# Self-attention's q and k projected once and stacked by matmul, the second cross-attention's negative maxima added by matmul, the last MLP's high parts first, with two accumulators

## Chip, cores and metric

One Trainium2 chip, all 8 cores, each with its own half of the rows of one of four sequences. The metric is the device time of the slowest core in microseconds (us).

## What is computed

Two transformer blocks on x (4 x 512 x 256) with a context (4 x 64 x 192), 16 heads of 16 columns. The reference, cut:

```python
# block 0, float weights
x = x + softmax(q(LN(x)) @ k(LN(ctx)).T / 4) @ v(LN(ctx)) @ Wproj + bproj     # xa
x = x + gelu_erf(LN(x) @ W1 + b1) @ W2 + b2                                   # mlp0, down0
# block 1, each weight rounded to 256 levels between its min and max
x = cross_attn(LN(x), LN(x), q1, k1, v1, o1) + x                              # sa
x = cross_attn(LN(x), ctx, q2, k2, v2, o2) + x                                # xb
h, gate = split(LN(x) @ ff1 + b)                                              # mlp1
x = (h * gelu(gate)) @ ff2 + b + x                                            # down1
```

## The kernel before

A core has two halves (b = 0, 1) of 256 rows: its own and the other core's of the same sequence. It computes block 0 for both, because self-attention needs keys and values of all 512 rows, and from self-attention on only its own. A half is two tiles of 128 rows. The stages follow each other as a1, xa (first cross-attention), a3, mlp0/down0, b1, sa, b2, xb (second cross-attention), b3, mlp1/down1; a1, a3, b1, b2 and b3 are norms. Stages xb, b2 and b3 go tile by tile.

Every step has a name such as `max:sa:0:1:0` (a prime marks b = 1 in the lists), and `SEQUENCE` gives for each engine the full order of its steps, written out. An engine works through its list strictly; a step waits on semaphores for its inputs, and on TensorE for the release of its PSUM bank or pair of banks (8 banks, `claim`). `order()` chooses the banks, and puts in matmuls of the identity (`warm`, line 1079) where its estimates leave TensorE a gap. SyncE issues the loads in the order `FIRST`.

A norm has these steps: `ln` (VectorE statistics, then GpSimd's power, lines 1599 to 1601 and 961 to 964), `lz` (normalise, 1613), `lt` (transposes, 1128, then gain and bias on ScalarE and VectorE, 1404 and 1619), and where the next product takes high and low parts, `lh` (high, 1412 and 1632) and `ll` (low, 1626). `lb` adds the bias rows to the residual on GpSimd (992).

Weights of block 1: `stats` (VectorE reductions, 1761 and 1763) find max and min of each; `ext`, `spread` and `scal` turn them into scales, part of it on GpSimd (1031 to 1062, `coefs` at 1050); `level` (ScalarE, 1468) and `int` (GpSimd, 1013) write the integers in rounds of 512 columns. mlp0's weights are split in `whi` (ScalarE, 1368) and `wlo` (GpSimd, 1000), its hidden units in `hhi` and `hlo` (GpSimd, 1006).

Products in high and low parts run as fp32r matmuls (one record each in the trace); full-float matmuls leave two records, transposes one.

Self-attention takes scores in tiles of 64 rows: for one head, rows hold its 16 columns four times over, in high and low parts, so that one product gives high times high and both crossed terms, and some rows for the negative maximum. To fill these stacks before the change, `wide` copies q1 and k1 so that each head's columns stand four times, a product (line 1069) gives the repeated q and k for four heads (`q:sa:j`, `k:sa:j`: 8 matmuls into one bank), ScalarE writes a first pass (1422) and VectorE adds the low part (1639). `max:sa` are score products (1174) with VectorE's maximum (1652); `neg:sa` (1672 to 1674, transposes 1197) and `nstack` (1476, 1682) bring the maxima into q's stack; `exp:sa` (1215, ScalarE's Exp 1491) and `val:sa` (1253) follow, the latter in four column tiles of 32. `out1` (1278, 1707, 1709), `out2` (1287) and `out3` (1069, residual 1721 or 1723) normalise and project.

The cross-attentions have `max` (1187, 1658), `neg` (1693, 1205, 1441) and `nlow` (1701) for the maxima in high and low parts, `kq` (1240) for transposed scores, `exp` (1228, a small matmul on `sel` that adds the maxima to kq's bank), `val` (1268). In mlp1, each of 8 steps has 8 matmuls, high and low in turn; ScalarE's gelu (1519), VectorE's product with the gate (1743), the high and low of the hidden units (1524, 1748) and `down1` (1343) follow, into one bank for both tiles of rows; `acc1` (1737) adds both to the residual and SyncE stores (942).

## Time and profile before

| | |
|---|---|
| median of 3 runs | 154.89 us (154.7 to 157.11) |
| profiled execution | span 153.6 us on the slowest core, 151.5 us on the fastest; median of the runs less this span 1.3 us |
| TensorE, VectorE, ScalarE, GpSimd busy | 144.6, 114.7, 97.7, 69.7 us |
| warm matmuls among TensorE's | 25.9 us |
| granted TensorE clock | 1.00 on all cores |

The profile is of one execution, and its times are those of the slowest core. A matmul's time overlaps its neighbour's, so what a group of matmuls costs is read from the starts or from the chain of work that ended last, and not from the mean of one. The profiled execution has no time of its own beside the span; the runs' median lies 1.3 us above.

### The profile page before, as it was taken

To read this page: it belongs to the slowest core of one execution; us is meant where nothing else is said; L and a number is where in the kernel's file an instruction comes from. 1 tells how busy PE (TensorE), PEld (TensorE's weight loads), DVE (VectorE), ACT (ScalarE), POOL (GpSimd) and SP (SyncE) were. 2 spreads that over 40 slices of the span, in tenths; PEclk is the share of its full clock that TensorE was granted. 3 is DMA by queue.
4 is the path that set the end of the run, shared out by engine and by line. 5 is a ranking of instruction groups with operands and counts; after the bars stand their busy time and mean duration, and the time that the engine had idled before them with its cause. 6 is when DMAs were issued, how large, how long until landed. Compare 5 with 4: busy or idle time off the path is not lost.

```text
span 153.6 us, 3563 instructions; the slowest of 8 cores (151.5 to 153.6 us)
## 1 busy us (share of the span) xinstructions
PE 144.6 (94%) x1288; PEld 121.0 (79%) x1288; DVE 114.7 (75%) x259; ACT 97.7 (64%) x185; POOL 69.7 (45%) x132
## 2 busy tenths in 40 slices
PE   5999989999999998999899989999999999999990
PEld 5988666877889997899788876565588878889990
DVE  5767869999999998969998998871056752771772
ACT  3031259971786759999996999999811266433850
POOL 7402425494598989966777800000003860127000
PEclk9999999999999999999999999999999999999999
DMA  5899999970000000000000000000000000000002
GB/s 140 187 284 287 292 321 324 362 280 11 2 2 4 0 0 4 0 0 4 2 0 0 4 0 0 2 4 0 4 0 0 0 4 0 0 4 0 4 0 70
DMA packets 2769, 10.00 MB, mean 65 GB/s; under 512 B 448, under 2 KB 768, under 8 KB 2112
## 3 DMA queue, kind: packets, MB, share of 16 engines
q1 hardware_dynamic: 2672, 9.73, 20.8%
q8 instruction: 11, 0.18, 0.5%
q14 instruction: 6, 0.05, 0.1%
q10 hardware_dynamic: 80, 0.05, 0.1%
HBM read 9.51 MB, written 0.26 MB: 64 GB/s over the span
## 4 chain that ended last, share of the span: by engine, by line
PE 63%; POOL 11%; DMA 10%; DVE 7%; issue 3%; SPq 2%; ACT 1%; POOLq 0%; DVEq 0%
PE banks L1069 20%; DMA raw<-in_w_dram 10%; PE banks L1079 6%; PE banks L1253 5%; POOL hid_lo L1006 5%; PE banks L1215 4%; PE banks L1174 4%; PE banks L1240 4%; PE banks L1319 3%; PE banks L1187 3%; PE banks L1343 3%; PE banks L1268 2%; PE banks L1128 2%; PE banks L1278 2%; PE banks L1287 2%
## 5 line engine op out<-in xcount | busy, mean ns | idle before, releaser
L1079 PE MATMUL banks<-ident 128*128 128x128 f32 x162 | 25.9, 303 | 1.6 <-POOL ident L950 1.6
L1079 PEld LDWEIGHTS banks<-ident 128*128 128x128 f32 x162 | 22.9, 212 | 3.5 <-POOL ident L950 1.6
L961 POOL TENSOR_SCALAR vareps<-meanvar 128x2 f32<-128x2 f32 (+1 forms) x10 | 2.0, 197 | 43.1 <-DVE meanvar L1601 42.8
L1652 DVE TENSOR_REDUCE negmax_of<-banks 128x4 f32<-128x1024 f32 x16 | 19.1, 1220 | 0.5 <-PE banks L1174 0.4
L992 POOL TENSOR_TENSOR xs<-xs,rows 128x256 f32<-128x256 f32 x16 | 11.6, 742 | 13.1 <-DVE lo_b L1626 4.6
L1491 ACT ACTIVATE probs<-banks 128x1024 f32<-128x1024 f32 x16 | 15.6, 1028 | 0.4 <-PE banks L1215 0.2
L1763 DVE TENSOR_REDUCE ext<-raw 128x1 f32<-128x512 f32 (+1 forms) x20 | 13.2, 671 | 1.5 <-DMA raw<-in_w_dram 1.5
L1000 POOL TENSOR_TENSOR w_lo<-w,w_hi 128x512 fp32r<-128x512 f32 x8 | 10.1, 1276 | 6.7 <-ACT w_hi L1368 6.7
L1761 DVE TENSOR_REDUCE ext<-raw 128x1 f32<-128x512 f32 (+1 forms) x20 | 12.9, 669 | 0.0
L1006 POOL TENSOR_TENSOR hid_lo<-hid,hid_hi 128x256 fp32r<-128x256 f32 x16 | 11.5, 749 | 0.0
L1468 ACT ACTIVATE lev_kv<-raw,qs 128x512 int16<-128x512 f32 x12 | 8.4, 720 | 2.3 <-POOL qs L1062 2.3
L1013 POOL TENSOR_SCALAR ints<-lev_kv,qs 128x512 fp32r<-128x512 int16 x12 | 9.2, 770 | 0.8 <-ACT lev_kv L1468 0.8
L1319 PE MATMUL banks<-w_hi,hid_hi 128*128 128x256 f32 x32 | 9.4, 294 | 0.0
L1069 PE MATMUL banks<-hi_a,w_hi 128*128 128x256 f32 x32 | 9.0, 281 | 0.0
L1253 PE MATMUL banks<-probs,vx 128*32 128x256 f32 x128 | 9.0, 387 | 0.0
L1319 PE MATMUL banks<-w_lo,hid_hi 128*128 128x256 f32 x32 | 8.9, 280 | 0.0
L1319 PE MATMUL banks<-w_hi,hid_lo 128*128 128x256 f32 x32 | 8.9, 279 | 0.0
L1069 PE MATMUL banks<-lo_a,w_hi 128*128 128x256 f32 x32 | 8.9, 277 | 0.0
L1069 PE MATMUL banks<-hi_a,w_lo 128*128 128x256 f32 x32 | 8.9, 277 | 0.0
L1507 ACT ACTIVATE hid<-banks,vec 128x256 f32<-128x256 f32 x16 | 7.2, 473 | 2.3 <-PE banks L1069 2.0
L1404 ACT ACTIVATE full_b<-banks,vec 128x256 f32<-128x256 f32 (+1 forms) x8 | 3.9, 508 | 7.4 <-PE banks L1128 7.4
L1069 PE MATMUL banks<-hi_b,wide_k 128*128 128x256 f32 x32 | 8.2, 292 | 0.0
(222 smaller groups left out, 422.8 us busy)
## 6 DMA issues: line engine op xcount, KB each, us to landing
raw<-in_w_dram SPq DMA_DIRECT2D x3, 1024.0 KB, 22.5
raw<-in_w_dram SPq DMA_DIRECT2D x4, 512.0 KB, 15.6
w<-in_w_dram SPq DMA_DIRECT2D x2, 1024.0 KB, 17.1
rows<-in_rows_dram SPq DMA_DIRECT2D x1, 640.0 KB, 12.8
xs<-in_x_dram SPq DMA_DIRECT2D x2, 256.0 KB, 5.0
w<-in_w_dram SPq DMA_DIRECT2D x2, 256.0 KB, 6.7
w<-in_w_dram SPq DMA_DIRECT2D x2, 192.0 KB, 6.4
out_dram<-xs SPq DMA_DIRECT2D x2, 128.0 KB, 2.0
```

The lines of the kernel that those rows point to most:

```text
L992: nc.gpsimd.tensor_tensor(xs[:, T * b + t, :], xs[:, T * b + t, :], rows[:, r, :], ALU.add).then_inc(S(f"biased{b}"), 1)
L1000: nc.gpsimd.tensor_tensor(w_lo[:, o:o + ROUND], raw, w_hi[:, o:o + ROUND].bitcast(F32), ALU.subtract).then_inc(S("w_split"), 1)
L1006: nc.gpsimd.tensor_tensor(hid0_lo[b][:, m, :], hid0[b][:, m, :], hid0_hi[b][:, m, :].bitcast(F32), ALU.subtract).then_inc(S("hid0_lo"), 1)
L1013: nc.gpsimd.tensor_scalar(ints1[:, o:o + ROUND], levels(int(rest[0])), qs[:, 4, i:i + 1], qs[:, 3, i:i + 1], ALU.min, ALU.max).then_inc(S( ...
L1069: last = nc.tensor.matmul(out_, lhs, rhs, start=(i == 0), stop=(i == len(pairs) - 1))
L1079: nc.tensor.matmul(o[:, 0:WARM_N], ident[:], ident[:, 0:WARM_N], start=True, stop=True)
L1253: mm = nc.tensor.matmul(bank(pv)[VW * j:VW * j + VW, 0:Q], vx[:, kt, h * VS:h * VS + VW], probs[:, (KT * qd + kt) % NP, j % 2 * 2 + j // 2 ...
L1319: mm = nc.tensor.matmul(o[:, t * D:t * D + D], lhs, rhs, start=(m == 0 and t == 0 and i == 0), stop=(m == M - 1 and i == 2), skip_group_ch ...
L1491: nc.scalar.activation(dst, o, ACT.Exp, scale=SCALE).then_inc(release(key), 1)
L1652: nc.vector.tensor_reduce(negmax_of[:, g, t, 4 * qd:4 * qd + 4].rearrange("p (h par) -> p par h", par=2), o.rearrange("p par (h k) -> p pa ...
L1761: nc.vector.tensor_reduce(ext[0:p_, c_max:c_max + 1], raw, AX.X, ALU.max).then_inc(S(which), 1)
L1763: nc.vector.tensor_reduce(ext[0:p_, c_min:c_min + 1], raw, AX.X, ALU.min, negate=True).then_inc(S(which), 1)
```

## The change

- q1 and k1 are projected without repetition: `q:sa:f` and `k:sa:f` (f = 0, 1) are 4 matmuls of 128x256 each. ScalarE writes the high part, VectorE the low part, and `stk:q:j`, `stk:k:j` stack them for four heads by 4 matmuls of 32 rows with a matrix of zeros and ones (`pick`), into a pair of banks that ScalarE copies out. `wide` and `coefs` go.
- `neg:sa` has 2 transposes in place of 4; `nstack` multiplies and adds for each of two heads (4 small copies in place of 2 on ScalarE for the first quad).
- xb: `neg`, `nlow` and the products on `sel` go. kq of four heads fills a pair of banks, and `exp:xb:m:c` adds the maxima by 8 full-float matmuls, each with one column of maxima broadcast to 64 columns as weights and `ident` as the moving side, in column tiles of 64. One Exp of 512 columns takes the place of two of 256.
- mlp1: the four matmuls on high parts (`mhi`) need only `lh`; those on low parts follow. down1 adds into a bank for each tile of rows, and each has its own last sum and store.
- `stats` reduce 1024 columns in one instruction (for the small weights two of 512 each), 20 in place of 40.
- The loads of w1 and w2 stand ahead of the bias rows and of all of block 1's weights.
- All four lists are new. In xa, out3 of b = 0 stands ahead of val of b = 1, and no `stats` ahead of the second half's `neg`. q:sa:0, k:sa:0 and k:sa:1 stand ahead of down0:5'. In xb both tiles' `lt` stand ahead of `q:xb`. Levels 8 to 19 stand behind self-attention's first exponentials, most of them in xb, as do the integers; `int:17` is ahead of `ln:b3:0`, and `table:tanh` behind the last `lh:b3`.
- `hid1`, b3's tiles and the new parts have other places in SBUF; the planner has other estimates, and so other numbers of warm matmuls.

```diff
-STAT = 512
+STAT = 1024
...
+SWEPT = [(n, n + 2) for n in range(0, QSMALL, 2)] + [(n, n + 1) for n in range(QSMALL, NCH)]
+SWEEPS = (len([n for n, z in SWEPT if z <= QSMALL]), len([n for n, z in SWEPT if z > QSMALL]))
...
-FIRST = ("x0", "vec", "ctx", "q", "k0", "v0", "x1", "proj", "w1_2", "rows", "w1_0", "w2", "w1_3", "w1", "w1_1",
-         "w1_6", "w1_4", "w1_5")
+FIRST = ("x0", "vec", "ctx", "q", "k0", "v0", "x1", "proj", "w1", "w2", "rows", "w1_0", "w1_1", "w1_3", "w1_2",
+         "w1_4", "w1_5", "w1_6")
...
-                        pe.wait_ge(S(f"{wn}_wide"), F)
-                        for i in range(2):
-                            pairs = []
-                            for kt in range(F):
-                                w = wide[wn][:, kt, 2 * int(rest[1]) + i, :]
-                                pairs += [(w, hi_t["b1", b][:, kt, :]), (w, lo_t["b1", b][:, kt, :])]
-                            mm = product(o[:, i * Q:i * Q + Q], pairs)
+                        wait_weights(pe, wn)
+                        pairs = []
+                        for kt in range(F):
+                            w = weight(wn, kt, int(rest[1]) * 128, 128, whole=False)
...
+                elif name == "stk":
+
+                    kind, j = rest[0], int(rest[1])
+                    pe.wait_ge(S("section_set"), set_tiles)
+                    drained(pe, (f"{kind}:sa:{j // 2}", b))
+                    o = claim(pe, key)
+                    for i, of in enumerate((hi_part, lo_part)):
+                        for r in range(2):
+                            a = 64 * (j % 2) + 32 * r
+                            mm = nc.tensor.matmul(o[:, r, 0:Q], pick[a:a + 32, "qk".index(kind), i, :],
+                                                  of[kind, b][a:a + 32, j // 2, :], start=(i == 0), stop=(i == 1),
+                                                  tile_position=(a, 0))
                     mm.then_inc(done(key), 1)
...
-                    for h2 in range(2):
-                        for t in range(T):
-                            mm = nc.tensor.transpose(o[:, h2 * Q + t * 128:h2 * Q + t * 128 + 128],
-                                                     neg_cols[:, qd, t, h2, :].bitcast(F32), ident[:])
+                    for t in range(T):
...
+                elif name == "exp" and rest[0] == "xb":
+
+                    m, c = int(rest[1]), int(rest[2])
+                    for t in sets("xb")[c]:
+                        drained(pe, (f"max:xb:{m}:{t}", b))
+                    o = bank(key)
+                    for i in range(2):
+                        for r in range(2):
+                            for n, t in enumerate(sets("xb")[c]):
+                                a = (i * len(sets("xb")[c]) + n) * 128
+                                for hl in range(2):
+                                    h = 8 * r + 4 * m + 2 * i + hl
+                                    mm = nc.tensor.matmul(o[NK * hl:NK * hl + NK, r, a:a + 128],
+                                                          negmax["xb", b][:, t, h:h + 1].broadcast_to([128, NK]), ident[:],
+                                                          start=False, stop=True, tile_position=(0, NK * hl),
+                                                          skip_group_check=True)
+                    mm.then_inc(done(key), 1)
+                elif name == "kq" and rest[0] == "xb":
+
+                    m, c = int(rest[1]), int(rest[2])
+                    drained(pe, (f"q:xb:{c}", b))
+                    drained(pe, ("ck:xb", 0))
+                    o = claim(pe, (f"exp:xb:{m}:{c}", b))
+                    c_, n = columns("xb", c)
+                    for i in range(2):
+                        for r in range(2):
+                            p_ = slice(64 * r, 64 * r + 64)
+                            nc.tensor.matmul(o[:, r, i * n:i * n + n], kcb["xb"][p_, m, 2 * i:2 * i + 2, :].rearrange("p h k -> p (h k)"),
+                                             qx["xb", b][p_, m, c_], start=(i == 0), stop=False, tile_position=(64 * r, 0),
+                                             skip_group_check=True)
                 elif name == "exp":
...
-                elif name == "mlp1":
+                elif name in ("mhi", "mlp1"):
+
                     m = int(rest[0])
                     wait_weights(pe, "ff1")
-                    pe.wait_ge(S("lo_t_b30"), F * len(sets("b3")))
-                    o = claim(pe, key)
+                    if name == "mhi":
+                        for e in (ACT_, DVE_):
+                            pe.wait_ge(S(f"hi_b30_{e}"), len(sets("b3")))
+                        o, of = claim(pe, (f"mlp1:{m}", b)), hi_t["b3", 0]
+                    else:
+                        pe.wait_ge(S("lo_t_b30"), F * len(sets("b3")))
+                        o, of = bank(key), lo_t["b3", 0]
                     for i, a in enumerate((HID, 0)):
-                        pairs = []
                         for kt in range(F):
-                            w = weight("ff1", kt, a + m * 128, 128, whole=False)
-                            pairs += [(w, hi_t["b3", 0][:, kt, :]), (w, lo_t["b3", 0][:, kt, :])]
-                        mm = product(o[:, i * Q:i * Q + Q], pairs)
-                    mm.then_inc(done(key), 1)
+                            mm = nc.tensor.matmul(o[:, i * Q:i * Q + Q], weight("ff1", kt, a + m * 128, 128, whole=False),
+                                                  of[:, kt, :], start=(name == "mhi" and i == 0 and kt == 0),
+                                                  stop=(name == "mlp1" and kt == F - 1), skip_group_check=True)
+                    if name == "mlp1":
+                        mm.then_inc(done(key), 1)
                 elif name == "down1":
...
-                    acc = ("acc1", 0)
+                    m, t = int(rest[0]), int(rest[1])
+                    acc = (f"acc1:{t}", 0)
                     o = claim(pe, acc) if m == 0 else bank(acc)
                     wait_weights(pe, "ff2")
                     pe.wait_ge(S("hid_lo"), hid_index[(f"hid:{m}", 0)] + 1)
-                    for t in range(T):
-                        for i, part in enumerate((hid1_hi, hid1_lo)):
-                            mm = nc.tensor.matmul(o[:, t * D:t * D + D], part[:, m, t * 128:t * 128 + 128],
-                                                  weight("ff2", m, 0, D, whole=False), start=(m == 0 and t == 0 and i == 0),
-                                                  stop=(m == M - 1 and i == 1), skip_group_check=True)
+                    for i, part in enumerate((hid1_hi, hid1_lo)):
+                        mm = nc.tensor.matmul(o[:, 0:D], part[:, m, t * 128:t * 128 + 128],
+                                              weight("ff2", m, 0, D, whole=False), start=(m == 0 and i == 0),
+                                              stop=(m == M - 1 and i == 1))
...
-                        bias, scale = (units[:, 1, 1:2], coefs[:, 0:1]) if name == "q" else (units[:, 0, 1:2], units[:, 0, 0:1])
-                        nc.scalar.activation(stacked(name, int(rest[1]), b), o.rearrange("p (h n) -> p h n", h=2),
-                                             ACT.Identity, bias=bias, scale=scale).then_inc(S(f"{name}_first{b}"), 1)
+                            ins = nc.scalar.mul(hi_, o[:, 0:Q], prods[:, 0:1])
+                        else:
+                            ins = nc.scalar.copy(hi_, o[:, 0:Q])
+                        ins.then_inc(S(f"{name}_hi{b}"), 1)
                     elif inst == "xa":
                         c_, w = columns(inst, rest[1])
...
+                elif name == "stk":
+                    kind, j = rest[0], int(rest[1])
+                    o = filled(act, key)
+                    if kind == "q":
+                        ins = nc.scalar.copy(stacked(kind, j, b), o[:, :, 0:Q])
+                    else:
+                        act.wait_ge(S("section_set"), set_tiles)
+                        ins = nc.scalar.activation(stacked(kind, j, b), o[:, :, 0:Q], ACT.Identity, bias=ones_k[:, 0:1])
+                    ins.then_inc(release(key), 1)
...
-                        dve.wait_ge(S(f"{name}_first{b}"), first_index[key])
-                        s_ = stacked(name, int(rest[1]), b)
-                        nc.vector.scalar_tensor_tensor(out=s_, in0=o.rearrange("p (h n) -> p h n", h=2),
-                                                       scalar=coefs[:, 1:2] if name == "q" else units[:, 0, 2:3], in1=s_,
-                                                       op0=ALU.mult, op1=ALU.add).then_inc(release(key), 1)
+                        dve.wait_ge(S(f"{name}_hi{b}"), first_index[key])
+                        f = int(rest[1])
+                        hi_, lo_ = hi_part[name, b][:, f, :].bitcast(F32), lo_part[name, b][:, f, :]
+                        if name == "q":
+                            ins = nc.vector.scalar_tensor_tensor(out=lo_, in0=o[:, 0:Q], scalar=prods[:, 0:1], in1=hi_,
+                                                                 op0=ALU.mult, op1=ALU.subtract)
+                        else:
+                            ins = nc.vector.tensor_tensor(lo_, o[:, 0:Q], hi_, ALU.subtract)
...
-                    s_ = q_stack[:, 2 * qd:2 * qd + 2, :]
-                    nc.vector.tensor_tensor(s_, o.rearrange("p (h n) -> p h n", h=2), s_, ALU.add).then_inc(release(key), 1)
+                    for h2 in range(2):
+                        s_ = q_stack[:, 2 * qd + h2, :]
+                        ins = nc.vector.scalar_tensor_tensor(out=s_, in0=o[:, 0:Q], scalar=head_rows[:, h2:h2 + 1], in1=s_,
+                                                             op0=ALU.mult, op1=ALU.add)
+                    ins.then_inc(release(key), 1)
```

The lists around self-attention and xb, after the change:

```
PE:  ... lt:b1:0 down0:0' down0:1' down0:2' down0:3' down0:4' q:sa:0 k:sa:0 k:sa:1 down0:5' down0:6' down0:7' q:sa:1
     stk:q:0 stk:k:0 stk:q:1 ext:1 stk:k:3 stk:k:1 max:sa:0:0:0 max:sa:0:0:1 v:sa lt:b1:0' stk:q:2 max:sa:0:1:0
     max:sa:0:1:1 stk:q:3 spread:1 stk:k:2 k:sa:0' k:sa:1' max:sa:0:3:0 ck:xb max:sa:0:2:1 stk:k:0' ...
     lt:b2:0 lt:b2:1 q:xb:0 q:xb:1 max:xb:0:0 kq:xb:0:0 max:xb:0:1 max:xb:1:1 exp:xb:0:0 kq:xb:0:1 max:xb:1:0
     kq:xb:1:1 kq:xb:1:0 exp:xb:1:1 exp:xb:1:0 exp:xb:0:1 val:xb:1:0 val:xb:0:0 val:xb:1:1 val:xb:0:1 ...
DVE: ... acc0:0' acc0:1' ln:b1:0' ln:b1:1' q:sa:1 ext:1 lz:b1:0' max:sa:0:0:0 max:sa:0:0:1 max:sa:0:1:0 ll:b1:0:0'
     ll:b1:0:1' max:sa:0:1:1 scal:1:0 k:sa:0' max:sa:0:3:0 k:sa:1' max:sa:0:2:1 max:sa:0:2:0 max:sa:1:0:1
     max:sa:1:0:0 scal:1:2 neg:sa:0 ck:xb ...
```

## Rows read from the trace of the kernel before

**Rows 1.** Windows: stage, length, each engine's busy us, PEclk, DMA share, GB/s.
```profile
11.10:33.90 22.80, 22.17 (x203) 16.28 (x203) 19.54 (x42) 13.60 (x28) 10.77 (x12) 1.00 0.98 315
...
40.40:66.10 25.70, 24.58 (x205) 23.77 (x205) 24.02 (x50) 20.33 (x46) 23.22 (x48) 1.00 0.01 2
66.10:91.60 25.50, 24.42 (x191) 21.21 (x189) 23.61 (x38) 23.09 (x38) 16.45 (x33) 1.00 0.01 2
91.60:110.90 19.30, 19.30 (x232) 11.26 (x231) 10.83 (x19) 18.14 (x22) 0.00 (x0) 1.00 0.01 2
110.90:138.20 27.30, 26.75 (x270) 22.89 (x270) 16.25 (x48) 10.55 (x29) 8.95 (x16) 1.00 0.01 1
138.20:150.10 11.90, 11.86 (x98) 11.62 (x96) 6.41 (x16) 6.63 (x16) 2.94 (x4) 1.00 0.01 1
```

**Rows 2.** Windows of line 1079 alone, the warm matmuls: PE, then its weight loads.
```profile
66.10:91.60 25.50, 3.02 (x14) 2.02 (x14) 1.00 0.01 2
91.60:110.90 19.30, 1.30 (x8) 0.90 (x7) 1.00 0.01 2
110.90:138.20 27.30, 10.72 (x76) 9.57 (x76) 1.00 0.01 1
```

**Rows 3.** Timeline, 17 to 37 us: start, us, engine, instruction, idle ahead.
```profile
17.29 2.77 POOL L992 TENSOR_TENSOR xs<-xs,rows 128x256 f32<-128x256 f32 x4 [4.52 <-DMA rows<-in_rows_dram]
20.16 0.69 DVE L1763 TENSOR_REDUCE ext<-raw 128x1 f32<-128x512 f32 x1 [1.51 <-DMA raw<-in_w_dram]
21.29 0.50 PE L1228 MATMUL banks<-neg_t_xa,sel 64*128 64x256 f32 x4 [0.63 <-DVE neg_t_xa L1701]
34.99 1.73 PE L1079 MATMUL banks<-ident 128*128 128x128 f32 x14
```

**Rows 4.** The chain of waits in order of time: start, us, what, number.
```profile
66.14 6.72 PE banks L1069 x56
...
93.00 0.43 PE banks L1215 x4
...
93.85 0.67 PE banks L1215 x8
...
108.17 2.73 PE banks L1253 x48
...
136.75 1.56 PE banks L1079 x14
```

**Rows 5.** Timeline of GpSimd and TensorE in the first MLP.
```profile
41.61 1.30 POOL L1000 TENSOR_TENSOR w_lo<-w,w_hi 128x512 fp32r<-128x512 f32 x1
53.30 0.46 POOL L1050 TENSOR_TENSOR coefs<-units,prods 128x1 f32<-128x1 f32 x2
60.27 0.66 PE L1128 MATMUL banks<-ident,rowz_b 128*128 128x128 f32 x4 [0.69 <-DVE rowz_b L1613]
```

**Rows 6.** Timeline of VectorE and ScalarE ahead of the first exponential.
```profile
88.82 0.17 DVE L1672 TENSOR_TENSOR negmax_sa<-negmax_of 128x8 f32<-128x8 f32 x1 [0.19 <-DVE negmax_of L1652]
89.86 1.40 DVE L1639 SCALAR_TENSOR_TENSOR k_stack<-banks,units,k_stack 128x512 fp32r<-128x512 f32 x2
85.27 1.32 ACT L1468 ACTIVATE lev_proj<-raw,qs 128x512 int16<-128x512 f32 x2
91.62 0.50 PE L1215 MATMUL banks<-q_stack,k_stack 64*128 64x256 f32 x4
```

**Rows 7.** Costliest groups of ScalarE, 91.6 to 110.9 us: busy, mean ns.
```profile
L1491 ACT ACTIVATE probs<-banks 128x1024 f32<-128x1024 f32 x16 | 15.6, 1028 | 0.4 <-PE banks L1215 0.2
```

**Rows 8.** Timeline of VectorE in the second cross-attention, first tile.
```profile
122.22 0.19 DVE L1693 TENSOR_REDUCE neghl_xb<-negmax_xb 128x32 f32<-128x32 f32 x1
123.37 0.35 DVE L1701 SCALAR_TENSOR_TENSOR neg_t_xb<-banks,lower,neg_t_xb 128x128 fp32r<-128x128 f32 x1 [0.45 <-ACT neg_t_xb L1441]
```

**Rows 9.** Timeline of ScalarE and VectorE around the last MLP.
```profile
140.65 1.48 ACT L1519 ACTIVATE hid<-banks,vec,qs 128x256 f32<-128x256 f32 x3 [3.05 <-POOL ints L1013]
150.17 0.88 DVE L1737 SCALAR_TENSOR_TENSOR xs<-banks,prods,xs 128x256 f32<-128x256 f32 x2 [1.40 <-PE banks L1343]
```

376 lines of the change are left out of this document (209 added, 167 removed).

## The prediction, made before the changed kernel was run

> **What bounds the kernel now.** I read the cores first (151.5 to 153.6 us, granted clock 1.00), then the span cut into stages, then the chain that ended last, and last the timelines of each engine. The page's sum says that TensorE is busy for 94% of the span, but that is no proof that it does needed work: the kernel fills its waits with matmuls on the identity (warm matmuls, line 1079). The stages [rows 1] with the warm matmuls taken out [rows 2] give the real picture. From 40.4 to 110.9 us TensorE is nearly full of needed work, with VectorE beside it (24.0 of 25.7 us, then 23.6 of 25.5 us) up to 91.6 us, and ScalarE beside it (18.1 of 19.3 us) after that. From 110.9 to 138.2 us it is different: some 10 of 27.3 us are warm matmuls, so that stage is a chain of short steps, and only a shorter chain helps. From 138.2 to 150.1 us (last MLP) TensorE is the bound. After it stands a tail of 3.5 us for the last sums and the store.
>
> The sum is made on the profiled span, 153.6 us; the median of the runs, 154.89 us, is 1.3 us above it, and I carry these 1.3 us unchanged.
>
> **Start to the first MLP (0 to 40.4 us).** VectorE waits 1.51 us in its queue for weights that are needed only for the statistics, with the low part of the negative maxima (line 1701) queued behind [rows 3]. TensorE, which waits for that part, stood idle for 0.63 us only, as it had other work. The new order has no statistic there. What is saved is 0.6 us. The larger edit: out3 of the first half goes ahead of the second half's val. Before, out3 was the last of the two, VectorE's residual and norm of the first half stood ahead of out1 of the second, and TensorE filled in 14 records of warm matmuls, 1.73 us, up to 36.9 us [rows 3]. Now the norm runs beside val (1.0 us), and the statistics between them are fewer. I take 1.1 us. The statistics themselves: 40 sweeps of 512 columns become 20 of 1024, the same columns with half of the starts; that is beside other work and off VectorE's waits, so nothing here (it would show in the first MLP, where VectorE is 24.0 of 25.7 us busy [rows 1]). The first MLP's weights arrive earlier, and the rows of biases later, with 1.5 MB more ahead of them: 5 us at the 315 GB/s of that stage [rows 1]. GpSimd got them at 17.3 us [rows 3] and they are wanted only after out3, over ten us further on, so nothing. Term: -1.7 us, ends 0 and -2.5.
>
> **First MLP (40.4 to 66.1 us).** It holds 32 groups of six matmuls. 56 equal ones in a row took 6.72 us, 0.12 each [rows 4], so at most 23 us of 25.7; the rest is transposes and gaps, as the 0.69 us before the transposes of b1 [rows 5]. That gap hangs on GpSimd, 23.2 of 25.7 us busy [rows 1], which has the lows of the hidden units, the scalars and the norm's power in one queue. From it go one split of a weight (1.3 us, now ahead of the MLP) and two small steps for coefs (0.2 us each, with as much again around each) [rows 5]. GpSimd's list up to that norm becomes 2 us shorter, then acc0 of the first half decides, and TensorE is the bound. Term: -1.4 us, ends 0 and -2.2.
>
> **Projections of self-attention, up to its first exponential (66.1 to 91.6 us).** Removed on TensorE: 12 groups of eight matmuls, 12 x 8 x 0.12 = 11.5 us. Added: 6 groups of four, 2.9 us, and 12 stacking steps (stk) of four matmuls of 32 rows. No row has 32 rows. The nearest are the score groups of four with 64 rows in pairs: 0.43 us when alone, 0.67 us for two groups of the same kind in a row, so 0.24 each and 0.2 for the change of kind [rows 4]. I take 0.24 and eight changes of kind, 4.5 us; the ends are 12 x 0.12 = 1.4 us (all four at once) and 12 x 0.48 = 5.8 us (none at once, each a change). So TensorE loses 4.1 us of work. On ScalarE four copies of 1,024 columns to the wide weights go, 12 first passes of 512 columns become 6 of 256 and 12 stacking copies of 512, and some nine of the level passes (512 columns, a step of 0.61 us [rows 6]) move behind the exponentials; so its list is not longer. On VectorE 12 passes of 512 columns at a step of 0.66 us [rows 6] become 6 of 256 columns, a little over half of it each, 0.36 us.
>
> VectorE sets the end of this stage. Its list from the last down0 (66.1) to the first quad's negative maxima (88.8 [rows 6]) took 22.7 us. Nine long passes (5.9 us) leave it, three short ones (1.1 us) stay behind that point, one maximum less stands ahead (1.15 us), and I allow 0.4 us for a new wait on ll, which sits behind ScalarE's five stk copies. That is 17.1 us. But three projections are now ahead of the last down0, which puts it 1.44 us later. From the maxima to the first exponential it was 2.8 us, with a level pass and v in ScalarE's way; without them and with four small copies for two, 2.0 us. Together 22.7 + 2.8 = 25.5 against 1.44 + 17.1 + 2.0 = 20.6. Term: -4.9 us. If ScalarE falls behind because each stk waits for a pair of banks, half of it is left; the ends are -2 and -6.
>
> **Exponentials (91.6 to 110.9 us).** 16 passes with a mean of 1.03 us, of which the next one covers 0.1 [rows 7], plus three levels; only one level stays here, 1.2 us less. TensorE was full as well: its warm matmuls, 1.3 us, can go, and neg:sa has two transposes in place of four, each one record of 0.11 us like those of the warm run [rows 4], so 0.22 us less in each of three. The multiply-add that follows it is two halves in place of one on VectorE, which has 8 us free here [rows 1]. Both engines allow -1.4 us; ends -0.5 and -2.
>
> **Second cross-attention, up to the last MLP (110.9 to 138.2 us).** Removed, once for each of two tiles: the reduction to hi and lo, a transpose, ScalarE's copy, VectorE's correction, in a chain from 122.2 to 123.7 us [rows 8], so 1.5 us a tile of pure waiting, and eight small matmuls on sel. Added: for each of four exp:xb eight matmuls of 128 columns in full float, in pairs of column tiles of 64. A full-float matmul of 128 columns is two records: 14 records took 1.56 us, 0.22 a matmul [rows 4]. Eight are 1.78 us alone, 0.89 in full pairs. The nearest row for column tiles is self-attention's val, four tiles of 32 columns: 24 matmuls of 256 columns in 48 records took 2.73 us, 0.11 each, where one alone would be 0.44. So column tiles over all 128 rows do overlap, and I take 0.9 us, or 1.1 with the change of kind; in all 4 x 0.9 = 3.6 against 1.3 us for what goes. The order changes too: both norms now stand ahead of q, so the first maximum starts 1.5 us later, while the second tile's is 1 us earlier. On the old clock q starts at about 118.9, when both tiles' VectorE half of lt is through. From there TensorE has, at 0.22 us for each 128 full-float columns and half or an eighth of it where tiles share the array, q 1.8 us, four max 1.8, kq 1.8, exp 3.6, val 0.9, out1 to out3 3.1, nine changes of kind 1.8, and about 1.2 us of waits (max on q's copies, out1 on val's, out3 on out2's): 16.0 us, to 134.9, against 133.6. That is 1.3 us longer, with hardly a warm matmul left. Then the last norm takes what it did, and three level passes stand in ScalarE's and GpSimd's queues ahead of it (ln:b3 is behind int:17), for which I add 0.4 us. Against this the high parts start before ll is done, 0.6 us earlier. Term: +1.1 us; ends -1.5 and +4.7.
>
> The Trainium skill (TensorE: Matmul & The Clock Gate, "The mechanism") says that a weight load overlaps running matmuls only where the row group differs, and column tiles share all rows. By that, the pairs would not overlap and the term would be 3.5 us worse. The trace's val rows, 0.11 us a matmul, speak against it.
>
> **Last MLP and tail (138.2 to 153.6 us).** The same 64 and 32 matmuls, 11.8 us. The gelu's table now loads after the last lh and no longer in the stage before, but before, ScalarE waited 3.05 us, at the end for integers [rows 9], so its first gelu comes hardly later after the start of the products than it did; eight banks cover that, and TensorE stays the bound. With two accumulators one final sum runs beside the last matmuls: of 0.88 us on VectorE one step of 0.44 goes [rows 9]; the last store's issue and flight stay. Term: -0.4 us.
>
> **Sum:** -1.7 - 1.4 - 4.9 - 1.4 + 1.1 - 0.4 = -8.7; 153.6 - 8.7 = 144.9 us span, 146.2 us of time. All the good ends together give 140.3, which needs every one; a little over half of the way is 142.8, which I take as the low end.
>
> **Rivals.** (1) The column pairs do not overlap, or their weight loads don't: exp:xb takes 1.8 us in place of 0.9. 146.2 + 3.5 = 149.7. For it: no row has pairs of 64 columns; against: val. (2) The gain of self-attention is lost to ScalarE and banks: stk has a copy of its own in the way of every maximum, and takes pairs of banks. 146.2 + 2.5 to 4.5, about 149.7; if TensorE's ordered list waits as well in the first MLP (integers of q1 and k1 arrive late), up to 152, which is no measurable change. For it: before, the two steps for stacking shared one bank fill; against: ScalarE loses wide and the levels. (3) Slower than before: the granted clock falls from 1.00 to 0.5, which no row shows [rows 1]. Self-attention loses 11.5 us of full-array matmuls and gets row tiles and waits. Once fallen, the needed 12 us in the last MLP take 24, or the 15 us around the projections take some 12 more: 146.2 + 12 = 158. It decides when more than 9 us of TensorE work falls into the slow level. Against it: the warm matmuls, 2 to 10 us a stage [rows 2], are placed where gaps are. (4) The change does what it says but the reordered fill is worse in front, +2: inside the first case's range.
>
> **Chances.** Forecast 0.66, (1) 0.10, (2) 0.18, (3) 0.06. The range: 142.8 at the low end, and 150.3 at the high end, which takes in (1) and the greater part of (2). Two per cent, 3.1 us, is about what a measurement of this kernel can tell from no change. Faster by over 2% (under 151.8): 0.87; within: 0.08; slower: 0.05.
>
> **What would show it.** In the changed profile: first matmul of the first MLP near 38.7 us; TensorE's first group of exp:sa near 83.6; last val near 101.5; a stk step of 0.24 to 0.45 us; exp:xb at 0.9 to 1.1 us, and no long warm run between q and out3; the stage from the last val to the first high part 28 to 29 us; the last MLP 11.8 us without a gap; one final sum, not two, after the last matmul. The prediction is wrong if exp:xb takes near 1.8, if VectorE waits for stk copies, or if the clock is under 1.00 anywhere behind the start.

## The result, and the profile after

The changed kernel stands at 0.973 of the kernel before, 95% interval 0.969 to 0.978, so some 151.1 us against 155.25. The forecast was 146.2 us and its range ended at 150.3: the sign was right, the size twice too large. This ratio leaves out 17 of the change's 20 executions, because in each of those one to three single cores read a mean TensorE clock under 0.98. The median of all 20 is 156.8 us (150.5 to 160.1), against 155.25 (154.6 to 157.5) for the kernel before. Over all executions the change is thus no gain at all, and the runs below show that the lost clock belongs to the change: in 52 further executions of the kernel before, made beside these runs, none of 416 core spans reads under 0.98 (five read 0.988 or 0.989, the others 0.994 or more).

The 160 spans of cores in these 20 executions, sorted by their mean granted clock:

| clock | cores | median span, us |
|---|---|---|
| 0.995 and more | 90 | 147.2 |
| 0.98 to 0.995 | 42 | 148.5 |
| 0.95 to 0.98 | 11 | 151.5 |
| 0.93 to 0.95 | 13 | 154.6 |
| under 0.93 | 4 | 156.2 |

A mean clock of 0.934 over a span of 154.6 us is, as an estimate, some 20 us at half clock. In 14 of the 20 executions at least one core read 0.934 or less, and these took 156.2 to 160.1 us.

The profiled execution took 151.29 us, its span is 149.3. First its cores (span, mean granted clock):

```profile
core 1: 149.3 us, clock 0.989
core 2: 148.0 us, clock 0.999
...
core 4: 147.8 us, clock 0.986
...
core 7: 148.6 us, clock 0.989
```

Core 2 in the stages of [rows 1], cut at the same events (first matmul of the first MLP, last down0, first exp:sa, last val, first high part, last down1):

```profile
38.20:66.10 27.90, 26.50 (x216) 25.73 (x217) 26.07 (x42) 19.39 (x47) 25.52 (x47) 1.00 0.01 1
66.10:85.60 19.50, 18.03 (x151) 13.60 (x149) 17.81 (x33) 16.13 (x31) 9.37 (x26) 1.00 0.00 1
85.60:103.60 18.00, 17.12 (x219) 9.91 (x219) 10.25 (x21) 16.79 (x20) 0.76 (x1) 1.00 0.01 2
103.60:132.30 28.70, 27.31 (x310) 23.67 (x307) 14.53 (x42) 13.57 (x31) 11.30 (x19) 1.00 0.01 2
132.30:144.60 12.30, 11.99 (x98) 11.61 (x96) 8.10 (x20) 9.36 (x20) 4.52 (x6) 1.00 0.00 0
```

Against [rows 1]: the first MLP with the moved projections is 27.9 us where 25.7 stood, the rest of the projections 19.5 for 25.5, the exponentials 18.0 for 19.3, the second cross-attention 28.7 for 27.3, the last MLP 12.3 for 11.9. Cores 1, 4 and 7 took 21.0 us in the second of these stages, for this reason (TensorE alone, core 1, then core 2; columns are busy us with records, clock, DMA):

```profile
66.00:69.00 3.00, 2.58 (x29) 1.00 0.00 0
69.00:72.00 3.00, 3.00 (x28) 1.00 0.00 0
72.00:75.00 3.00, 2.52 (x21) 0.94 0.03 5
75.00:78.00 3.00, 3.00 (x15) 0.50 0.00 0
78.00:81.00 3.00, 3.00 (x26) 0.99 0.00 0
```

```profile
69.00:72.00 3.00, 3.00 (x28) 1.00 0.00 0
72.00:75.00 3.00, 2.53 (x22) 1.00 0.00 0
75.00:78.00 3.00, 3.00 (x27) 1.00 0.02 5
```

Core 1's TensorE runs 3.4 us at 0.50, the 1.2 GHz level, from 74.6 us on, and core 2, with the same work and the same waits ahead, does not. Ahead of the fall lay this, on core 1 (the eight products of v:sa and four transposes had ended just before it):

```profile
71.27 0.38 PE L1207 MATMUL banks<-hi_part,pick 32*128 32x256 f32 x2
71.47 0.31 PE L1207 MATMUL banks<-lo_part,pick 32*128 32x256 f32 x2
71.72 0.51 PE L1231 MATMUL banks<-k_stack,q_stack 64*128 64x256 f32 x4
72.40 0.50 PE L1231 MATMUL banks<-k_stack,q_stack 64*128 64x256 f32 x4 [0.18 <-DVE negmax_of L1757]
...
73.63 0.19 PE L1165 MATMUL banks<-ident,prods 12*128 12x12 f32 x1 [0.29 <-DVE negmax_of L1757]
```

Stacking steps of 32 rows, maxima of 64 rows and two waits for VectorE, with hardly a full-array matmul. Before, full-array products of the wide weights stood among them. Core 4 fell at 68.4 us, behind the same sort of stretch. I call the two places P1 (falls that begin 3.6 to 3.8 us behind the last down0) and P2 (8.4 to 9.1 us behind it).

The first MLP's new hole is at 61.4 us on core 2. TensorE, then VectorE:

```profile
61.13 0.28 PE L1404 MATMUL banks<-w_hi,hid_lo 128*128 128x256 f32 x1
62.26 0.36 PE L1114 MATMUL banks<-hi_b,ints 128*128 128x256 f32 x1 [0.85 <-issue]
62.46 0.28 PE L1114 MATMUL banks<-lo_b,ints 128*128 128x256 f32 x1
```

```profile
57.03 1.21 DVE L1872 TENSOR_REDUCE ext<-raw 128x1 f32<-128x1024 f32 x1
58.16 2.33 DVE L1870 TENSOR_REDUCE ext<-raw 128x1 f32<-128x1024 f32 x2
60.41 1.75 DVE L1719 TENSOR_TENSOR lo_b<-full_b,hi_b 128x256 fp32r<-128x256 f32 x2
60.28 2.47 POOL L1055 TENSOR_TENSOR hid_lo<-hid,hid_hi 128x256 fp32r<-128x256 f32 x3 [0.54 <-ACT hid_hi L1609]
```

The releaser is called "issue", but the next product reads lo_b, which VectorE finished at 62.16 us, queued behind three sweeps of 1024 columns. In the kernel before, lo_b stood behind six sweeps of 512 columns and took as long (0.94 and 0.75 us), but its first reader stood behind the last down0, and TensorE did not wait (core 7):

```profile
63.69 0.94 DVE L1626 TENSOR_TENSOR lo_b<-full_b,hi_b 128x256 fp32r<-128x256 f32 x1
64.76 0.75 DVE L1626 TENSOR_TENSOR lo_b<-full_b,hi_b 128x256 fp32r<-128x256 f32 x1
66.09 0.28 PE L1069 MATMUL banks<-lo_b,wide_k 128*128 128x256 f32 x1
```

The changed kernel has three of these projections ahead of down0:5', and so lo_b is wanted earlier. The eight matmuls on ident (core 2):

```profile
116.37 1.09 PE L1286 MATMUL banks<-ident,negmax_xb 128*64 128x128 f32 x16
...
119.36 2.84 PE L1286 MATMUL banks<-ident,negmax_xb 128*64 128x128 f32 x48
```

1.09 us alone and 0.93 each where three follow each other. The last products of out3 in this stage, before (core 7) and after (core 2), and the one wait of the last MLP (core 1):

```profile
132.46 1.10 PE L1069 MATMUL banks<-ints,o_t_xb 128*128 128x256 f32 x4
125.87 1.93 PE L1114 MATMUL banks<-ints,o_t_xb 128*128 128x256 f32 x8
143.46 0.35 PE L1433 MATMUL banks<-ints,hid_hi 128*128 128x256 f32 x1 [0.28 <-DVE hid_lo L1856]
```

### The profile page after: what moved, and what is told of

The parts are those of the page before. It is cut to its first block, busy times and chain, and to the rows that moved or that the text cites. A ratio compares the mean times of both kernels' runs of the same rounds, so it can differ in the third digit from the quotient of the medians.

```text
span 149.3 us, 3478 instructions; the slowest of 8 cores (146.4 to 149.3 us)
## 1 busy us (share of the span) xinstructions
PE 137.5 (92%) x1264; PEld 113.3 (76%) x1264; DVE 105.9 (71%) x231; ACT 93.9 (63%) x183; POOL 69.3 (46%) x129
## 4 chain that ended last, share of the span: by engine, by line
PE 40%; DVE 25%; POOL 11%; ACT 8%; issue 6%; DMA 6%; SPq 1%; DVEq 0%; ACTq 0%; POOLq 0%
PE banks L1114 7%; DVE negmax_of L1757 7%; DMA xs<-in_x_dram 6%; PE banks L1244 4%; PE banks L1338 4%; PE banks L1404 4%; POOL hid_lo L1055 3%; PE banks L1124 3%; PE banks L1270 3%; PE banks L1286 3%; DVE six L1692 2%; DVE ext L1872 2%; POOL rstd L1013 2%; POOL ints L1062 2%; DVE rowz_b L1706 2%
## 5 line engine op out<-in xcount | busy, mean ns | idle before, releaser
L1124 PE MATMUL banks<-ident 128*128 128x128 f32 x124 | 20.0, 309 | 1.6 <-POOL ident L999 1.6
L1124 PEld LDWEIGHTS banks<-ident 128*128 128x128 f32 x124 | 17.9, 219 | 3.0 <-POOL ident L999 1.5
L1872 DVE TENSOR_REDUCE ext<-raw 128x1 f32<-128x1024 f32 (+2 forms) x10 | 11.9, 1198 | 0.0
L1870 DVE TENSOR_REDUCE ext<-raw 128x1 f32<-128x1024 f32 (+2 forms) x10 | 11.9, 1203 | 0.0
L1338 PE MATMUL banks<-probs,vx 128*32 128x256 f32 x128 | 8.4, 385 | 0.0
L1692 DVE BATCH_NORM_STATS2 six<-xs 128x6 f32<-128x256 f32 x16 | 6.5, 409 | 2.4 <-DMA xs<-in_x_dram 2.2
L1270 PE MATMUL banks<-q_stack,k_stack 64*128 64x256 f32 x64 | 7.2, 316 | 1.1 <-ACT probs L1588 0.4
```

Of the source, the lines that this page charges most:

```text
L1124: nc.tensor.matmul(o[:, 0:WARM_N], ident[:], ident[:, 0:WARM_N], start=True, stop=True)
L1270: mm = nc.tensor.matmul(o[:, par, h2 * Q:h2 * Q + Q], k_stack[r:r + ST, hp, kt * 128:kt * 128 + 128], q_stack[r:r + ST, hp, :], start=True ...
L1338: mm = nc.tensor.matmul(bank(pv)[VW * j:VW * j + VW, 0:Q], vx[:, kt, h * VS:h * VS + VW], probs[:, (KT * qd + kt) % NP, j % 2 * 2 + j // 2 ...
L1870: ins = nc.vector.tensor_reduce(to, raw, AX.X, ALU.max)
L1872: ins = nc.vector.tensor_reduce(to, raw, AX.X, ALU.min, negate=True)
```

## The experiments

Each run is told by its profile's stages and by its executions, since the share of cores that fall is the question. Every variant starts from the changed kernel where nothing else is said. The listing routine is `order()`; it puts in warm matmuls by its own estimate, and `EXTRA` asks it for more ahead of the steps named. In the changed kernel it puts five into the projection stage: two at 7.6 and 9.0 us behind the last down0, three just ahead of the exponentials.

**Does lost full-array work make the cores fall?**

e1: nine more warm matmuls. The edit names eight steps, but those ahead of the first three got none: in the trace the first warm matmul still stands 7.6 us behind the last down0 (three in a row there), so all nine lie at P2 or later.

```
+ EXTRA = {max:sa:0:0:0: 2, max:sa:0:1:0: 2, max:sa:0:1:1: 2, stk:k:2: 2, max:sa:0:3:0: 2, max:sa:0:2:0: 2,
+          max:sa:1:0:1: 2, stk:k:2': 2}
+ n += EXTRA.get(k[1:], 0)
```

> The changed kernel with nine more warm matmuls (11 in place of 2) in the projection stage, between down0's end and the first exp:sa. Theory A (the clock falls on single cores because the narrow projections took full-array work out of this stage): the share of cores with a granted clock of 0.995 or more, 90 of 160 in the changed kernel, rises above 85 in 100, windows of 3 us between 66 and 84 us all read 1.00, and the median over all executions falls from 156.8 to 149 to 152 us, although undisturbed cores may be up to 1.9 us longer (9 x 0.21). Theory B (what fell is not the amount of full-array work; the cores fall whatever lies there): the share stays near 56 in 100 and the median stays near 156.8 or rises by the added work.

Measured: executions at 152.8, 152.8, 153.1, 153.5 us. No core of the profile fell at P2, three of eight at P1 (core 4 below), and none of the 32 core spans reads under 0.98. Undisturbed cores took 2.2 us longer between last down0 and first exp:sa (21.7 for 19.5), so TensorE had no room for them. Theory A's "all windows 1.00" was wrong, and so was its time of 149 to 152 us; P2 was cured and P1 was not, so the next runs ask for the place.

```profile
66.00:69.00 3.00, 2.57 (x22) 0.92 0.00 0
69.00:72.00 3.00, 3.00 (x17) 0.51 0.00 0
72.00:75.00 3.00, 2.25 (x22) 1.00 0.02 5
```

e2: the kernel before, without its six warm matmuls of this stage.

```
+ if (PE, "down0:7", 1) in finish and (PE, "neg:sa:0", 0) not in finish: n = 0
```

> The kernel before without its 6 warm matmuls of the projection stage, all else as it was. Theory A: cores begin to fall below 0.995 as in the changed kernel, though fewer than its 70 of 160, since the wide projections still stand; the median rises above 155.3 us. Theory B: all clocks stay as in the kernel before and the time is 155.3 us or up to 1.3 us less (6 x 0.21).

Measured: ratio 1.004 (0.9996 to 1.0075), executions 155.0 to 157.1, no core of the profile fell. Of all 80 core spans none reads under 0.98 and two read 0.988 and 0.989. That is theory B's clock, but the time that it allowed was not gained: the projections took 0.7 us less and the exponentials 1.1 us more. So it was not the six warm matmuls that kept the clock in the kernel before; the rest of its work, the wide projections among it, sufficed.

e5: three more warm matmuls, two at P1 and one at P2.

```
+ EXTRA = {stk:k:0: 2, stk:q:2: 1, stk:k:2: 2}
```

> The changed kernel with three more warm matmuls in two places: two ahead of stk:k:0 (some 1 us after down0 ends, ahead of the place where four cores of four kernels fell, 3.6 to 4.0 us after down0's end) and one ahead of stk:q:2 and of the bank of stk:k:2 (ahead of the second place, 8 us after it). Theory A (a core falls in a short stretch without full-array work, so the place counts and not the amount): no window reads below 0.95 between 66 and 80 us on any core, every execution lies between 150 and 152 us, with 0.6 to 0.8 us paid for the three. Theory B (the amount counts): nine more matmuls still left three short falls, so three leave more, and the executions scatter from 151 to 158 us as in the changed kernel.

Measured: P1 0 of 8 cores, P2 2 of 8, and these for 10.2 us, which cost them 4.2 us each; one core fell at the start of the kernel, at 9.8 us for 6.8 us. Executions 150.8, 151.0, then 154.6 to 157.8. The place is confirmed for P1; at P2 one more was too little, and theory A's claim on the executions failed. Core 2:

```profile
72.00:75.00 3.00, 2.33 (x16) 0.86 0.00 0
75.00:78.00 3.00, 3.00 (x16) 0.50 0.02 5
78.00:81.00 3.00, 3.00 (x18) 0.50 0.00 0
81.00:84.00 3.00, 3.00 (x18) 0.50 0.00 0
```

e8: the changed kernel again.

> The changed kernel once more, beside the variants on one chip. If the scatter belongs to the kernel: the executions again spread from 150.5 to 160 us with a median of 155 to 157.5 us, and one to three cores of the profile show a fall of some 3.5 us at 0.50, 3.6 to 4 or 8 to 9 us after down0's end. If it belonged to the chip of the first runs: the median is 150.5 to 152 us.

Measured: 151.4 to 159.0 us and once 166.0 (the cores of one die at 0.81 to 0.85), median 157.6; P1 three cores, P2 one core (10.2 us). The spread is the kernel's.

e9, e12: is the start a third place? The changed kernel has 12 warm matmuls ahead of ctx:xa, the kernel before 21. e9 gives it 18, e12 takes the kernel before down to 12.

```
- WARM_COLD = 0.33        (e9)
+ WARM_COLD = 0.2135
+ n = int(gap * WARM_SHARE / (0.36 if gap > 4 else ...))   (e12)
+ n = 2 if k[1] == 'ctx:xb' else n                         (e12)
```

> The changed kernel with 18 in place of 12 warm matmuls ahead of ctx:xa at the start (the kernel before has 21), all else as it is. Theory C (a third place of falls is the start: TensorE waits 0.2 to 1.5 us for the first weights at 8 to 9.5 us in the changed kernel, and one core in each of two profiles fell at 10 us for 6.8 us, worth 4 us): no core shows a clock under 0.95 before 20 us, the first MLP starts within 0.3 us of before this edit (37.5 us), the falls at 68 to 76 us stay (2 to 4 cores of 8), and the executions above 153 us become fewer but do not go. Rival (the falls at the start are rare accidents of a chip): the executions spread as in the changed kernel, median 156 to 158 us.

> The kernel before with 12 warm matmuls ahead of ctx:xa in place of 21 and two behind it, as the changed kernel has them at its start. Theory C (the thinned start is what lets a core fall at 10 us): cores of the profile or some of the executions show it, the executions spread upward by 4 us (159 us) beside an undisturbed time of 154.5 to 155.5 us. Rival: 155.5 us throughout, as the kernel before.

Measured: e9 150.6 to 158.3, median 156.4, four cores fell at P2 and none at the start. e12 154.6 to 156.2, ratio 1.0005. The start is not what spreads the executions; whether 18 prevent the rare fall there (2 of 80 profiled cores with 12, none of 40 with 18) these counts can't say.

**First MLP.** e3 moves lo_b ahead of one sweep:

```
- stats:8:1 stats:8:0 stats:5:0 ll:b1:0:0 ll:b1:0:1 stats:4:0
+ stats:8:1 stats:8:0 ll:b1:0:0 ll:b1:0:1 stats:5:0 stats:4:0
```

> The changed kernel with VectorE's lo_b step (ll:b1:0, both halves) moved ahead of the sweep stats:5:0. Theory A (the first MLP ends late because that step is queued behind 1024-column sweeps): TensorE's wait of 0.85 us at 61.4 us goes, and the end of down0 comes 0.7 to 0.9 us sooner on every core (medians 65.4 to 64.6 us). Theory B (the wait only covers a general lack of VectorE time in this stretch): the wait comes back at another matmul, the end of down0 moves by under 0.3 us, or ext:1 and with it the k weights come later by as much.

Measured: the stage is 26.8 us on every core where 27.9 stood, 1.1 us less. The wait is gone, and lo_b itself took 0.79 us in place of 1.75; in the changed kernel it had lain beside GpSimd's hid_lo. The sweeps kept their length, so the run shows the place in the queue as the cause, not the merging of the sweeps.

```profile
59.69 0.79 DVE L1719 TENSOR_TENSOR lo_b<-full_b,hi_b 128x256 fp32r<-128x256 f32 x2 [0.20 <-ACT hi_b L1502]
60.40 3.46 DVE L1870 TENSOR_REDUCE ext<-raw 128x1 f32<-128x1024 f32 x3
```

Executions 149.6, 153.0, 153.6, 157.4; in the profiled one (149.6) one core fell at P1, none at P2.

**Second cross-attention.** e4 puts the old path (neg, nlow, sel) back; e13 changes GpSimd's order alone; e14 is the old path with GpSimd's norm steps early and the same number of warm matmuls as the kernel before.

```
- int:16 int:17 ln:b3:0 ln:b3:1 int:18                (e13)
+ ln:b3:0 ln:b3:1 int:16 int:17 int:18
```

> The changed kernel with the second cross-attention of the kernel before (neg, nlow and sel in place of eight matmuls on ident a half). Theory A (this part of the change costs 1.35 us): last val to the first high part of the last MLP falls from 28.7 to 27.4 us and undisturbed cores are shorter by 1.2 to 1.4 us. Theory B (that stage differs for another reason, such as the order around it): it stays at 28.3 to 28.7 us. The falls of the clock on single cores stay as they are by both.

> The changed kernel with GpSimd's layer norm steps ln:b3:0 and ln:b3:1 ahead of int:16 and int:17, nothing else moved. Theory A (0.35 us of the second cross-attention's stage is GpSimd's order): the transposes of the last layer norm start 0.4 us sooner, and last val to first high part falls from 28.7 to 28.3 us on every core. Rival (the ten and six warm matmuls that stand ahead of these transposes on TensorE set it): the stage stays at 28.7 us, since those matmuls take as long as before.

> The changed kernel with the old path of the second cross-attention, ln:b3 ahead of int:14 on GpSimd, and as many warm matmuls in this stretch as the kernel before has. Theory A (the eight matmuls on ident cost about 1 us of this stage): last val to first high part comes to 27.3 to 27.6 us, against 28.7 in the changed kernel. Rival (the cost is in the order around it): 28.2 to 28.7 us.

Measured, last val to first high part: e4 29.8, e13 29.0, e14 28.7, the changed kernel 28.7 us. e4 was no clean test: its norm step on GpSimd stood behind integers until 2.0 us after its input (VectorE's meanvar had ended at 126.74).

```profile
127.17 1.50 POOL L1052 TENSOR_SCALAR ints<-lev_kv,qs 128x512 fp32r<-128x512 int16 x2
128.75 0.19 POOL L1000 TENSOR_SCALAR vareps<-meanvar 128x1 f32<-128x1 f32 x1
129.03 0.55 POOL L1003 TENSOR_TENSOR rstd<-vareps,half 128x1 f32<-128x1 f32 x1
```

e13 freed that step: the first transposes began 26.0 us behind the last val where 26.3 stood. But the stage grew by 0.3 us, as the listing routine then laid 12 records of warm matmuls ahead of the second transposes:

```profile
128.95 0.44 PE L1173 MATMUL banks<-ident,rowz_b 128*128 128x128 f32 x2
129.23 1.50 PE L1124 MATMUL banks<-ident 128*128 128x128 f32 x12
130.57 0.41 PE L1173 MATMUL banks<-ident,rowz_b 128*128 128x128 f32 x2
```

e14 has neither fault, but one warm matmul (0.49 us, two records) in the way of its last exponentials. Counted from the last val, the last product of out3 ends at 22.7 us in the kernel before, 23.7 in e14 and 24.2 in the changed kernel. So of the 1.5 us up to there the new path costs some 0.5 us, or up to 1 if that warm matmul held up e14's chain; the rest comes with the old path too, from what stands around it, and how that divides is open. Behind out3, e14 loses its 0.5 us again, so the stage comes out alike.

**Towards a version that beats both.** e6 is e3 with e5. e7 is e3 with v:sa moved to P1, on ScalarE's list too, and what the listing routine then adds (three at P1, three in a row at P2); e10 is e7 with the 18 at the start; e11 is e6 with the 18 and four in place of two matmuls ahead of stk:k:2; e15 is e11 with GpSimd's order of e13 and two warm matmuls among the first val:sa left out; e16 is e15 with the second cross-attention tile by tile.

```
- stk:q:1 ext:1 stk:k:3 stk:k:1 max:sa:0:0:0 max:sa:0:0:1 v:sa       (e7, e10)
+ stk:q:1 ext:1 v:sa stk:k:3 stk:k:1 max:sa:0:0:0 max:sa:0:0:1
+ EXTRA = {stk:k:0: 2, stk:q:2: 1, stk:k:2: 4}                       (e11, e15, e16)
+ n = 0 if k[1] in ('val:sa:0:1', 'neg:sa:1') else n                 (e15, e16)
```

> The changed kernel with the lo_b step ahead of the sweep and three more warm matmuls in the two places. If the two act apart from each other: down0 ends 0.9 us sooner as in the run before, undisturbed cores are 146.7 to 147.2 us long at the longest, no core falls, and every execution lies at 149 to 151 us, 0.965 to 0.97 of the kernel before. If the falls have another cause than the places, single cores still read 0.99 or less and the median stays above 152 us.

> As the run before, but with real full-array work in the first place in place of warm matmuls: v:sa goes ahead of stk:k:3, and ScalarE's drain of it ahead of stk:k:1; the listing routine then adds six warm matmuls (three ahead of the first maxima, three ahead of stk:k:2). Theory A (place of the full-array work): no falls, and the time is within 0.5 us of the run before, since v:sa is only moved, or up to 1.3 us above for the warm matmuls. Theory B: single cores fall as in the changed kernel, and the second place, which v:sa left, gets worse.

> The 18 warm matmuls at the start, lo_b ahead of the sweep, v:sa ahead of stk:k:3 with the warm matmuls that the listing routine adds. All three places covered. Theory (three places, each by itself): the executions of 158 and 159 us that the version without the start's six still had go, all lie between 149.3 and 152 us, median 150.2 us, 0.967 of the kernel before. Rival (something else makes the long falls): one execution in four stays above 153 us.

> The 18 warm matmuls at the start, lo_b ahead of the sweep, two warm matmuls ahead of stk:k:0, one ahead of stk:q:2, four ahead of stk:k:2. Theory: the cluster of executions at 153.3 us that the version without the start's six had (its slowest core fell at the start, 10 to 17 us, and was 4 us longer) goes; all executions at 149.5 to 151.5 us; 0.4 us more than that version's undisturbed cores for the two added warm matmuls. Rival: the cluster at 153 us stays, and then the start is not what makes it.

> The version of 150.8 us (six more warm matmuls at the start, lo_b ahead of the sweep, two, one and four warm matmuls in the two places of the projection stage) with ln:b3 ahead of int:16, and without two warm matmuls that the listing routine had put between the first val:sa. Expected: from first exp:sa to last val 18.0 in place of 18.8 us, last stage before the MLP 28.3 in place of 28.7; together 1.1 us less, 149.7 us, 0.964 of the kernel before, if no core falls. Rival: without the two warm matmuls a core falls in the exponentials, or the two hold up nothing, and the time stays at 150.8 us.

> The run before, with the second cross-attention taken tile by tile (first row tile: transposes, query projection, maxima, kq, exp, val, while the second is still being projected) in place of all of one kind at a time. Theory (VectorE's drain of qx_xb, for which TensorE waits 0.70 us in the changed kernel, is then hidden): last val to first high part 27.5 us in place of 28.3, and the time 0.8 us less than in the run before. Rival (maxima and exponentials alternate and each waits for the one before): 28.3 us or up to 1 us more.

| | cores fallen at P1, P2, start in the profile | core spans under 0.98 in all executions | executions, us |
|---|---|---|---|
| kernel before, 52 executions | 0, 0, 0 of 8 | 0 of 416 | 154.6 to 157.6 |
| changed kernel, e4, e8, e9, e13, e14 together | 4, 12, 0 of 48 | 72 of 384, four of them one die of e8 | 39 of 48 above 152 |
| e3 | 1, 0, 0 of 8 | 6 of 32 | 149.6, 153.0, 153.6, 157.4 |
| e1 | 3, 0, 0 | 0 of 32 | 152.8, 152.8, 153.1, 153.5 |
| e5 | 0, 2, 1 | 11 of 56 | 150.8, 151.0, 154.6 to 157.8 x5 |
| e6 | 0, 0, 1 | 11 of 56 | 149.8, 153.3 x3, 153.5, 153.8, 156.7 |
| e7 | 0, 1, 0 | 2 of 48 | 149.6, 150.2, 150.7, 151.4, 158.0, 159.4 |
| e10 | 0, 1, 0 | 3 of 48 | 150.0, 151.1, 151.2, 158.2, 158.6, 158.7 |
| e11 | 0, 0, 0 | 4 of 48, one die of one execution at 0.81 to 0.88 | 150.4 to 150.9 x5, 167.5 once |
| e15 | 0, 0, 0 | 0 of 48 | 150.1, 150.3, 150.4, 150.4, 150.5, 150.8 |
| e16 | 0, 0, 0 | 0 of 48 | 150.5 to 151.2 x6 |

e6's profile shows one fall at the start, but in four of its six long executions cores read 0.966, the value that the falls of 10.2 us at P2 gave in e5. Its time is thus mostly not the start's. e11 changed both the start and P2, so that the long executions went does not tell which of the two it was; e9 and e10, with the start covered, kept theirs.

e10 went as its rival said: with P1 and the start covered and three matmuls at P2, from which v:sa had been taken, half of the executions are still 8 us longer. With four matmuls there (e11, e15, e16) none of 24 cores fell, and 17 of 18 executions lie within 1.1 us of each other. Core 0 of e15 at P1 and P2:

```profile
66.00:69.00 3.00, 2.77 (x30) 1.00 0.00 0
69.00:72.00 3.00, 2.94 (x28) 1.00 0.02 5
72.00:75.00 3.00, 2.39 (x19) 1.00 0.00 0
75.00:78.00 3.00, 3.00 (x28) 1.00 0.00 0
```

e15 is the version that beats both: 150.4 us, 0.969 of the kernel before (0.966 to 0.972), and 6.4 us under the changed kernel's median. Against the changed kernel's three best executions (150.5 to 151.6) it is no clear gain; what it gains is that the long ones are gone. It missed its 149.7: the exponentials gave 0.7 us (18.1 for 18.8), and GpSimd's order, with the warm matmuls that came with it as in e13, took 0.3 back. e16 as its rival: 29.4 us in that stage where e15 has 29.0.

## Why the prediction was wrong, step by step

The sum missed by 4.4 us of span (144.9 against 149.3 on core 1): 2.1 in the first MLP, 1.8 in the projections, of which 1.5 is clock, 0.9 in the stages behind them, less 0.4 at the start. The clock alone does not explain it: the best execution, whose slowest core took 148.1 us, stands at 150.5. Beside the span, the 1.3 us carried unchanged was too little. It was the median of some executions less the span of another; execution by execution, the kernel before lies 1.8 us above its slowest core, the changed one 1.8 to 2.8 us (median 2.1).

- **Start, -1.7.** Right in the sum; its two parts, 0.6 and 1.1 us, were not tested apart. The median first matmul of the first MLP moved from 39.35 to 37.7 us; on the slowest core it was -2.1.
- **First MLP, forecast 24.3 us plus 1.44 moved in, 25.7; measured 27.9.** Two steps failed. The first is "three projections are now ahead of the last down0, which puts it 1.44 us later": their products were priced and not what they read. lo_b came too late for them in VectorE's list, the prediction had the sweeps ahead of it "off VectorE's waits, so nothing here", and TensorE waited; e3 shows 1.1 us for it. The second is the -1.4 itself. TensorE was 24.6 of 25.7 us busy before [rows 1], so 1.1 us were idle in all, and no matmul of its own left the stage. With lo_b in time (e3) the stage is 26.8 us, 25.7 + 1.44 less 0.35: the shorter list of GpSimd gave 0.35 us. The wait ahead of b1's transposes went from 0.69 to 0.32 us.
- **Projections, -4.9; measured 21.0 on core 1, 19.5 on a core with full clock, forecast 19.1.** VectorE's list was costed well. What failed is "Against it: the warm matmuls ... are placed where gaps are" in rival 3. The clock did fall, on single cores, and behind stretches without full-array work, as that rival had it: adding such matmuls in the two places took the falls away. That it was the narrow projections that had taken the full-array work away rests on the comparison with the kernel before (e2), and whether the small matmuls or the short waits between them count more was not separated. Rival 3 had a chance of 0.06 and a time of 158. In the profiled execution a fall lasted 3.4 us and cost 1.5. But 14 of the 20 executions, at 156.2 to 160.1 us, had a core with some 20 us or more at half clock, some 7 us or more longer than its neighbours: by count, rival 3 is what most executions did. Falls hit nearly a third of the cores in such a profile (17 of 56), and the slowest of eight cores sets the time. The listing routine adds matmuls by its own estimate, and of its five in this stage none stood at P1 and two at P2, where cores still fell; e11 has seven in these places.
- **Exponentials, -1.4; measured -1.3.** Right.
- **Second cross-attention, +1.1; measured +1.35.** Right, and in its parts. Counted from the last val, out3's last product ends at 24.2 us where 22.7 stood (+1.5, forecast +1.3), the last norm's second transposes begin 1.8 us later (so +0.3 for GpSimd's order, forecast +0.4), and the first high part 1.35 us later (so 0.5 back, forecast 0.6). exp:xb took 0.93 to 1.09 us, as forecast, so rival 1 is refuted: pairs of column tiles over all 128 rows do overlap. The Trainium skill's sentence on row groups (TensorE: Matmul & The Clock Gate, "The mechanism"), as I read it ahead of the run, does not hold for these rows; its other sentence, that different tiles can load and multiply in parallel (TensorEngine Tiling (Array Packing), "Key Properties"), the rows bear out. By e14, the old path would have saved only some 0.5 to 1 us up to out3 and nothing in the whole stage.
- **Last MLP and tail, -0.4.** The stage took 12.3 us for 11.9, and the tail 3.2 for 3.5. Together +0.1: the one final sum saved its 0.3 us, and "TensorE stays the bound" without a gap was wrong. One product of down1 waited 0.28 us for VectorE's hid_lo and began 0.55 us behind the one before it, where 0.12 is usual; that is the 0.4 us.
- **Rival 2** did not come: TensorE's wait for the stk copies was 0.34 us.

## What to carry to other kernels

Look at full-array work stretch by stretch, not stage by stage: when matmuls of 32 or 64 rows replace full ones, look for stretches where these and short waits stand together, and put real or idle full-array matmuls there, ahead of the place and not behind it. On eight cores, judge a change by all executions and by each core's clock, since one profile of one execution showed 1.5 us of a loss that was 4 to 9 us in most executions. When products are moved ahead in one engine's list, price also what they read: where it stands in the other engine's list, and what is queued in front of it. And a stage whose bound has 1.1 us of idle time can't give 1.4 us unless work leaves it.

## What the runs showed of the hardware

- A core's TensorE fell to 0.50 for 3.4 us, 6.8 us or 10.2 us, while other cores with the same work kept 1.00: in the seven profiles of kernels with neither P1 nor P2 covered, 17 of 56 cores. A fall of 3.4 us cost 1.5 us, one of 10.2 us cost 4. In the 3 us ahead of core 1's fall (71.6 to 74.6 us) TensorE was busy 2.52 us and its longest wait was 0.29 us; core 2 was busy 2.53 us and kept its clock. The Trainium skill (TensorE: Matmul & The Clock Gate, "HAM oscillation — how this bites in real kernels") puts the falls that it describes down to idle gaps of TensorE; these had none of that kind, only small matmuls with short waits.
- VectorE's subtraction for lo_b (two of 128x256) took 1.75 us beside GpSimd's hid_lo and 0.79 us when moved by one place (e3), which had not been in any term; in the kernel before the two took 0.94 and 0.75 us.
- Eight full-float matmuls of 128 columns in pairs of column tiles of 64 took 1.09 us alone and 0.93 in a row, about half of the 1.78 us that they would take one by one (an estimate, at 0.22 us each [rows 4]); in the trace the two records of a pair start 6 to 7 ns apart, and the next pair 0.1 us later.
